# Scale rounds over all partitions and over pairs of tiles, and one more wait for GpSimd, in a two-layer feed-forward kernel

### What does this kernel compute?

```python
# layer 0: hidden 1792, rank 4
def _anemll_linear(x, w, su, sv):
    w_eff = w * (su @ sv)
    return jnp.einsum('bsh,oh->bso', x, w_eff)
a = _anemll_linear(x, gate_w, gate_su, gate_sv)
b = _anemll_linear(x, up_w, up_su, up_sv)
d = jax.nn.silu(a) * b
return _anemll_linear(d, down_w, down_su, down_sv)
# layer 1: Wg, Wu, Wd = dequant(q, s), one scale for each output row and 128 inputs
gate_score = jax.nn.silu(jnp.einsum('bsh,ih->bsi', x, Wg))
intermediate = gate_score * jnp.einsum('bsh,ih->bsi', x, Wu)
return jnp.einsum('bsi,hi->bsh', intermediate, Wd)
# whole: x = x + ffn0(cond0(x)); x = x + ffn1(cond1(x))
```

### What does the change do?

`pack_short` gets a copy for each net, `pack_short[:, n]`, with zeros in all partitions but the quarter of net n: GpSimd clears it ahead of the packing transfers, and VectorE fills three quarters with three operations instead of one over all. The paired gate/up rounds and all down rounds now contract over all 128 partitions; the single gate/up rounds stay on a quarter. The down tiles 1 and 2 become a pair, with a round of four and one of three matmuls of 256 columns, the second one placed between the two token halves of tile 0; VectorE multiplies the two tiles by halves. In the last net GpSimd's low part of unit u-1 waits for VectorE's half product of unit u.

```diff
-PAIR_FIRST = (2, 4)
+PAIR_FIRST = {"gate_up": (2, 4), "down": (1,)}
...
-        pack_short = place("pack_short", [P, H], F32R, at["pack"] + 4 * F1)
+        pack_short = place("pack_short", [P, 3, H], F32R, at["pack"] + 4 * F1)
...
+        def starts_pair(ph, j):
+            return ph.prep == "scale" and j in PAIR_FIRST[ph.kind]
         def before_pair(ph, j):
-            return is_seven(ph) and j + 1 in PAIR_FIRST
+            return starts_pair(ph, j + 1)
+        def down_blocks(part):
+            return range(HK) if part == 0 else range(HK, ACT_TILES)
...
# GpSimd
             nc.gpsimd.memset(pack_raw[:, :], 0.0).then_inc(pack_zero, 1)
+            nc.gpsimd.memset(pack_short[:, :, :].bitcast(F32), 0.0).then_inc(pack_zero, 1)
...
                     if j > 0:
+                        pool.wait_ge(half_done[0], halves_done(u, 0))
                         unit_lo(u - 1)
...
# VectorE, pair_product
+                    if ph.kind == "down":
+                        blocks = down_blocks(part)
+                        raw = raw_weights(ph, j)[:, blocks.start * P:blocks.stop * P].rearrange("p (k n) -> p k n", n=P)
+                        scale = ps_m[:, 0:len(blocks) * 2 * P].rearrange("p (k t n) -> p k t n", t=2, n=P)[:, :, n]
...
# VectorE, pack_short_factors
-                nc.vector.scalar_tensor_tensor(out=pack_short[:, :], in0=short_hi[:, :].bitcast(F32), scalar=sel[:, 3:4],
-                                               in1=short_part[:, :], op0=ALU.mult, op1=ALU.add).then_inc(pack_ready, 1)
+                dve.wait_ge(pack_zero, 2)
+                for n in range(3):
+                    rows = quarter(n)
+                    last = nc.vector.scalar_tensor_tensor(out=pack_short[rows, n, :], in0=short_hi[rows, :].bitcast(F32), scalar=sel[rows, 3:4],
+                                                          in1=short_part[rows, :], op0=ALU.mult, op1=ALU.add)
+                last.then_inc(pack_ready, 1)
...
# VectorE, a tile of down
-                    if nxt is not None and nxt.prep != "split":
+                    if before_pair(ph, 2 * i + jj):
+                        for part in range(2):
+                            pair_product(ph, 2 * i + jj + 1, part)
+                    elif nxt is not None and nxt.prep != "split" and not starts_pair(ph, 2 * i + jj):
                         tile_product(nxt, ni, njj)
...
# TensorE, scales (single rounds)
-                            last = nc.tensor.matmul(ps[:, q * P:(q + 1) * P], pack_short[quarter(g), k * P:(k + 1) * P],
+                            last = nc.tensor.matmul(ps[:, q * P:(q + 1) * P], pack_short[quarter(g), g, k * P:(k + 1) * P],
                                                     pack_long[quarter(g), cols], start=True, stop=True)
                 else:
-                    ks = range(k_count(ph))
-                    for k in sorted(ks, key=lambda k: (k % HK, k)):
-                        rows = quarter(2 + k // HK)
-                        last = nc.tensor.matmul(ps[:, k * P:(k + 1) * P], pack_long[rows, (ph.first + k) * P:(ph.first + k + 1) * P],
-                                                pack_short[rows, j * P:(j + 1) * P], start=True, stop=True)
+                    for k in range(k_count(ph)):
+                        last = nc.tensor.matmul(ps[:, k * P:(k + 1) * P], pack_long[:, (ph.first + k) * P:(ph.first + k + 1) * P],
+                                                pack_short[:, 2, j * P:(j + 1) * P], start=True, stop=True)
...
# TensorE, pair_scales
+                if ph.kind == "down":
+                    for n, k in enumerate(down_blocks(part)):
+                        last = nc.tensor.matmul(ps_m[:, n * 2 * P:(n + 1) * 2 * P], pack_long[:, (ph.first + k) * P:(ph.first + k + 1) * P],
+                                                pack_short[:, 2, j * P:(j + 2) * P], start=True, stop=True)
+                    last.then_inc(m_ready, 1)
+                    return
...
-                        last = nc.tensor.matmul(ps_m[:, to:to + 2 * P], pack_short[quarter(g), row:row + P],
-                                                pack_long[quarter(g), cols], start=True, stop=True)
+                        last = nc.tensor.matmul(ps_m[:, to:to + 2 * P], pack_short[:, g, row:row + P], pack_long[:, cols], start=True, stop=True)
...
# TensorE, the token halves c of down tile o
                             down_base(ph, o, c).then_inc(down_ready, 1)
+                            if c == 0 and before_pair(ph, o):
+                                pair_scales(ph, o + 1, 1)
```

More of the change, by code:

```diff
@@ L124, in plan_scales @@
         while j < ph.tiles:
-            if ph.kind == "gate_up" and j in PAIR_FIRST:
+            if j in PAIR_FIRST[ph.kind]:
                 scales[ph.name, j], scales[ph.name, j + 1] = Scales(m, done, done + 3), Scales(m, done, done + 4)
@@ L1316, in pair_product @@
                         dve.wait_ge(raw_in[raw_of[ph.name, j].slot], raw_count(ph, 0, j))
-                    raw = raw_weights(ph, j).rearrange("p (g h kn) -> p g h kn", g=2, h=2)[:, :, part].rearrange("p g (k n) -> p g k n", n=P)
-                    scale = ps_m[:, :].rearrange("p (g k t n) -> p g k t n", g=2, t=2, n=P)[:, :, :, n]
+                    if ph.kind == "down":
+                        blocks = down_blocks(part)
+                        raw = raw_weights(ph, j)[:, blocks.start * P:blocks.stop * P].rearrange("p (k n) -> p k n", n=P)
+                        scale = ps_m[:, 0:len(blocks) * 2 * P].rearrange("p (k t n) -> p k t n", t=2, n=P)[:, :, n]
+                    else:
+                        raw = raw_weights(ph, j).rearrange("p (g h kn) -> p g h kn", g=2, h=2)[:, :, part].rearrange("p g (k n) -> p g k n", n=P)
+                        scale = ps_m[:, :].rearrange("p (g k t n) -> p g k t n", g=2, t=2, n=P)[:, :, :, n]
                     nc.vector.tensor_tensor(raw, raw, scale, ALU.mult).then_inc(w_prod, 1)
@@ L1603, in seven_tile @@
                         pair_product(ph, j + 1, 0)
-                elif q > 0 and j not in PAIR_FIRST:
+                elif q > 0 and not starts_pair(ph, j):
                     tile_product(ph, 0, j + 1)
@@ L2140, in step @@
                             pair_scales(ph, 2 * i + jj + 1, 0)
-                        elif not (is_seven(ph) and 2 * i + jj in PAIR_FIRST):
+                        elif not starts_pair(ph, 2 * i + jj):
                             scales(nxt, ni, njj)
```

### Where does the old version spend its time?

One profiled execution on the slowest core, in us unless ns is written; L12 is line 12 of the kernel. 1 busy time (PEld: TensorE's weight loads), 2 busy tenths in 40 slices (PEclk: granted clock), 3 DMA queues, 4 the chain that ended last, 5 costly groups with the idle time before them and its releaser, 6 DMA issues.

```text
span 629.2 us, 8094 instructions
## 1 busy us (share of the span) xinstructions
PE 620.3 (99%) x2964; PEld 497.5 (79%) x2964; DVE 449.6 (71%) x540; ACT 315.2 (50%) x418; POOL 245.9 (39%) x197
## 2 busy tenths in 40 slices
PE   8999999999999999999999999999999999999996
PEld 6788888787778876787887777878788888788885
DVE  4475554644458999775347887645779998999987
ACT  5665524343634444442114454334657887478860
POOL 3670020000000007651024575530003998959986
PEclk9999999999999999999999999999999999999999
DMA  8750022201022113211202101242222121322203
GB/s 255 180 151 27 25 93 81 68 7 39 21 74 67 35 33 119 84 59 59 67 21 80 53 15 60 66 80 68 80 87 81 63 68 54 102 67 81 71 0 134
DMA packets 24474, 45.19 MB, mean 72 GB/s; under 512 B 9972, under 2 KB 12020, under 8 KB 24372
## 3 DMA queue, kind: packets, MB, share of 16 engines
q1 hardware_dynamic: 21972, 40.80, 20.9%
q0 software_dynamic: 2176, 3.36, 2.0%
q10 hardware_dynamic: 288, 0.52, 0.2%
HBM read 40.74 MB, written 2.10 MB: 68 GB/s over the span
## 4 chain that ended last, share of the span: by engine, by line
PE 87%; DVE 5%; ACT 3%; issue 2%; POOL 1%; DMA 0%; DVEq 0%
PE ps_down L1852 7%; PE ps_down L1853 7%; PE ps_down L1854 7%; PE ps_up L1852 4%; PE ps_up L1853 4%; PE ps_up L1854 4%; PE ps_gate L1852 3%; PE ps_gate L1853 3%; PE ps_gate L1854 3%; PE ps_m L2034 3%; PE ps_m L2035 3%; PE ps_gate L2034 3%; PE ps_up L2034 3%; PE ps_down L2034 3%; PE ps_down L2035 3%; PE ps_gate L2035 3%
## 5 line engine op out<-in xcount | busy, mean ns | idle before, releaser
L813 POOL TENSOR_TENSOR act_lo<-up,act_hi 128x512 fp32r<-128x512 f32 x14 | 18.6, 1326 | 191.9 <-ACT act_hi L1091 191.9
L1852 PE MATMUL ps_down<-act_hi,w_hi 128*128 128x512 f32 (+1 forms) x180 | 71.2, 396 | 0.0
L1853 PE MATMUL ps_down<-act_lo,w_hi 128*128 128x512 f32 (+1 forms) x180 | 70.3, 391 | 0.0
L1854 PE MATMUL ps_down<-act_hi,w_lo 128*128 128x512 f32 (+1 forms) x180 | 70.1, 389 | 0.0
L849 POOL TENSOR_TENSOR up_sum<-up_sum,up_more 128x1024 f32<-128x1024 f32 x14 | 33.8, 2412 | 64.5 <-DVE up_more L1418 64.5
L1302 DVE TENSOR_TENSOR w_lo<-w_raw,w_hi 128x512 fp32r<-128x512 f32 (+4 forms) x41 | 44.3, 1081 | 17.4 <-ACT w_hi L920 12.3
L920 ACT ACTIVATE w_hi<-w_raw 128x1024 fp32r<-128x1024 f32 (+4 forms) x30 | 27.0, 900 | 43.8 <-DVE w_raw L1309 22.0
L1852 PEld LDWEIGHTS ps_down<-act_hi,w_hi 128*128 128x128 f32 (+1 forms) x180 | 33.8, 188 | 7.8 <-issue 0.4
L1854 PEld LDWEIGHTS ps_down<-act_hi,w_lo 128*128 128x128 f32 (+1 forms) x180 | 33.8, 188 | 7.2
L1302 DVE TENSOR_TENSOR b_rows<-b_raw,b_hi 32x1024 fp32r<-32x1024 f32 (+2 forms) x23 | 25.4, 1104 | 19.2 <-ACT b_rows L938 12.0
L1853 PEld LDWEIGHTS ps_down<-act_lo,w_hi 128*128 128x128 f32 (+1 forms) x180 | 33.8, 188 | 6.7
(11 more groups left out here) (295 smaller groups left out, 1786.1 us busy)
## 6 DMA issues: line engine op xcount, KB each, us to landing
w_int<-in_ffn_gu SPq DMA_DIRECT2D x14, 512.0 KB, 3.5
w_raw<-in_cond_gu SPq DMA_DIRECT2D x9, 512.0 KB, 3.5
w_raw<-in_ffn_gu SPq DMA_DIRECT2D x9, 512.0 KB, 3.5
w_raw<-in_ffn_dn SPq DMA_DIRECT2D x8, 448.0 KB, 3.3
w_int<-in_ffn_dn SPq DMA_DIRECT2D x8, 448.0 KB, 3.1
xp<-in_x SPq DMA_DIRECT2D x8, 256.0 KB, 5.0
w_raw_third<-in_ffn_gu SPq DMA_DIRECT2D x4, 512.0 KB, 3.5
xp<-in_x SPq DMA_DIRECT2D x1, 2048.0 KB, 9.6
```

What stands on the lines that cost most here:

```text
L1852: nc.tensor.matmul(ps[0:m, :], w_hi[0:r, s, cols], rhs_hi(k, r), start=start and n == 0, stop=False)
L1853: nc.tensor.matmul(ps[0:m, :], w_hi[0:r, s, cols], rhs_lo(k, r), start=False, stop=False)
L1854: last = nc.tensor.matmul(ps[0:m, :], w_lo[0:r, s, cols], rhs_hi(k, r), start=False, stop=stop and n == len(ks) - 1)
```

### How fast was the old version?

| what | value |
|---|---|
| median of 3 runs | 631.33 us (631.0 to 631.62) |
| the profiled execution's own time | 630.82 us |
| its span | 629.2 us |
| PE busy | 620.3 us (99%) |
| DVE / ACT / POOL busy | 449.6 (71%) / 315.2 (50%) / 245.9 (39%) us |
| share of PE in the chain that ended last | 87% |
| PE clock granted | 9 tenths or more in all 40 slices |
| starts of two neighbouring 512-column matmuls of L1980 and L1981 in steady running | 222.12 and 222.35 us |
| short matmuls of 128 columns, gate/up (L1894) and down (L1900) | 48 and 56 |
| short matmuls of 256 columns (L1912) | 32 |
| GpSimd low part in the last net (L861) | started 496.05 us, took 2.88 us |
| VectorE half product in the same unit (L1426) | started 495.95 us, took 0.70 us |
| GpSimd waits for ScalarE's gate in the next unit (L856) | 0.74 us |

### Did it help?

The kernel needs nearly the same time, 0.27% less.

The changed kernel takes 629.72 us (median of 10 runs, 629.12 to 631.27), against 631.27 us for the kernel before in the same 10 rounds. The medians differ by 1.6 us. The ratio is 0.9973, 95% interval [0.9963, 0.9984]: faster by 1.7 us by the ratio, 1.0 to 2.3 by its interval. 627.3 us was forecast, with a range that ended at 629.4.

A forecast was written before the change was run, and what follows sets the result against it. TensorE, busy 99% of the span, was taken to bound the kernel. Savings of 1.9, 1.5 and 1.0 us made 4.4 us, less 0.4 us for stalls: 627.3 us, range 625.6 to 629.4.

The forecast's parts named there:

- two of its three gains: Three savings in layer 0's gated net: paired gate/up rounds 1.9 us, down pairs 1.5 us, single down rounds 1.0 us.
- The other two gains of the sum: Eight paired gate/up rounds saving 1.9 us and four single down rounds saving 1.0 us.
- TensorE bounds the net, so shorter rounds shorten the whole.: Layer 0's gated net: TensorE, busy 99% of the span, hardly waits, so a shorter round shortens the whole.
- Two rounds of each down phase become seven matmuls of 256 columns: 1.5 us.: Each down phase: two rounds (1.56 us) become seven 256-column matmuls (0.80 us), together 1.5 us.
- The 0.4 us set aside for stalls: Taken off the gain for small stalls, as down tile 1's second scales now follow tile 0's first token half.
- Four single down rounds lose the pauses of the quarter form: 1.0 us.: Single down rounds: lose only the pauses on entering and leaving quarter-partition form, about 0.25 us each, 1.0 us.
- The forecast's own rival: Full-partition 128-column matmuls run at a multiple of column time; ends near 633; slower by over 0.2% given 0.05.
- a stall of the down pair: The rival's other half: the new down pair stalls TensorE by over a microsecond in both phases.
- Eight paired gate/up rounds fall from 0.70 to 0.46 us: 1.9 us.: Paired gate/up rounds of layer 0's gated net: each falls from 0.70 to about 0.46 us, 1.9 us.
- GpSimd's wait is worth nothing.: Last net: GpSimd's low part starts some 0.6 us later, within its 0.74 us wait for the gate: no effect.

### Why the prediction missed: two of its three gains were hardly there

The sign was right, the size was not: 4.0 us were forecast and 1.6 measured (629.72 against 631.27 us, ratio 0.9973, interval [0.9963, 0.9984]). The main cause of the gain is the down pair: its rounds fall from 3.17 to 1.68 us in the traces. With the pair alone undone the kernel is no longer faster than before (ratio 0.9991, [0.9973, 1.0009]), and TensorE's way through the gated net of layer 0, from the first scale round to the second tile of the last net, takes 289.07 us, against 287.47 with the pair and 289.26 before. With the pair as the only rounds over all partitions it takes 287.96 us. Whole launches scatter too much to show this by themselves: that last kernel measured a ratio of 0.9991 ([0.9973, 1.0010]) with GpSimd's wait and 0.9979 ([0.9959, 0.9999]) without it. The other two gains of the sum, 2.9 us together, came to 0.4 us in the rounds.

- **TensorE bounds the net, so shorter rounds shorten the whole.** True where VectorE has slack, and false in the stretch before 250 us. There TensorE already waited 1.02 us for VectorE, which the forecast passed over as part of 99% busy. Rounds that end earlier only lengthened this wait, to 1.19 us, and the round started at the same distance from the first one as before. With four VectorE operations ahead of it halved, 1.09 us of that stretch went away and the kernel took 628.52 us.
- **Two rounds of each down phase become seven matmuls of 256 columns: 1.5 us.** Right: 1.49 us by the rounds, 1.60 us by the way through the net with the pair undone. The pair gains because its matmuls are half as many for the same columns. The 0.4 us set aside for stalls was not needed here: the low part of down tile 1 ended at 295.50 us, near the 295.3 forecast, and TensorE wanted it near 297. It made the miss smaller, by luck.
- **Four single down rounds lose the pauses of the quarter form: 1.0 us. This step failed.** The pauses shrank (the start on entering came 0.23 us behind its neighbour instead of 0.31, the one on leaving 0.28 instead of 0.34), but each matmul became slower, and the round costs 0.79 us either way. Over all partitions seven matmuls of 128 columns took 0.73 us, 0.104 each, and with 64 columns still 0.70: the cost hangs on the matmul and not on its columns. The forecast took 0.25 us of pauses off the round, where the trace has 0.09 on entering and 0.11 on leaving, and kept the quarter form's closer spacing inside it (seven in 0.59 us) for a form that does not have it. That spacing comes from two quarters at work side by side: before, the matmuls of a down round start two and two, less than 0.01 us apart (276.12 and 276.13, 276.29 and 276.29, 276.40 and 276.40). The forecast's own rival had named this, matmuls of 128 columns at a multiple of their column time; its other half, a stall of the down pair, did not come. The weight loads of such a round also follow each other every 0.11 us. The Trainium skill, page "TensorE: Matmul & The Clock Gate", section "LDWEIGHTS (loading the stationary operand)", puts a weight load at its columns divided by 1.2 in nanoseconds, by estimate 107 ns for 128 columns. The measured 0.104 and 0.100 us in the mean of a round, and 0.11 us from its second start on, agree with a round bounded by its weight loads; that they are the cause was not tested with fewer weight columns.
- **Eight paired gate/up rounds fall from 0.70 to 0.46 us: 1.9 us. This step failed twice.** The round that was read, at 222.66 us, held a wait: the matmul behind it took VectorE's low part, ready at 223.06 us, so the round cost 0.71 us before and 0.71 after. Five of the others cost 0.63 us before and 0.48 after, 0.15 us each. Then the two rounds that follow a long row of VectorE work gave back 0.35 us, so that the rounds gained 0.40 us net, and a wait for VectorE at 348 us took 0.10 us of that. With the eight rounds put back into quarters, the kernel took 629.83 us and the way through the net grew by 0.05 us; with the down pair undone and these rounds kept, it was 0.19 us under that of before.
- **GpSimd's wait is worth nothing.** The last net takes 144.45 us after and 144.44 before, and the wait alone on the kernel before makes no difference (ratio 1.0008, [0.9995, 1.0021]). But the step missed what the wait guards. Before, VectorE's half product started 0.02 to 0.12 us ahead of GpSimd's low part in each unit. Without the wait the changed kernel takes 638.86 us: a longer pause of VectorE in one unit (0.65 us for about 0.3) lets GpSimd start first, the product then takes 2.8 us instead of 0.70, and the order stays turned for the five units that are left of the half. With the rounds of gate/up and the single ones of down back in quarters, the kernel has no such pause in that unit, and there the wait could be left out for nothing (630.53 us, ratio 0.9979, [0.9959, 0.9999]). Why VectorE pauses there is open: all five traces whose VectorE program is this one (operand sizes apart) have it, and the five with one of three other VectorE programs have not. One of those three has a pause of the same size in another place, 0.37 us more than elsewhere at 381.35 us. In both places what VectorE had waited for was ready 0.4 us before it went on. That the stream of VectorE's instructions is behind it is a guess.

The Trainium skill, page "Trainium Architecture — The Big Picture", section "What this means for kernel authors", calls the SBUF ports shared by VectorE and GpSimd "an exclusive lock (not a bandwidth split)". The traces agree: whichever two-input operation starts first keeps its time, the product 0.70 us or the low part 2.40, and the other one is longer, 2.87 or 2.8 us. Were the product held up for the whole of a low part that started 0.13 us ahead of it, it would take 2.40 - 0.13 + 0.70 = 2.97 us, an estimate from the traces' own times, 0.15 over the 2.82 measured.

### What carries over to other kernels?

Before a shortened step is summed over its copies, read each copy and the next wait behind it: rounds that saved 0.15 us each brought 0.05 to 0.19 us in all, because waits for VectorE stood behind or ahead of some of them. Here the short matmuls were saved by their number and not by their columns: pairing two tiles in matmuls of 256 columns gained 1.5 us, and another form of the 128-column rounds nothing. Where two engines that share a path start within 0.1 us of each other, a pause of 0.4 us can turn their order; a wait that fixed it cost nothing here and saved the changed kernel 9 us.

### What did the runs show of the hardware?

- A full-partition fp32 matmul with its weight load of 128 columns follows the one before it by 0.11 us at 64 and at 128 columns (0.100 and 0.104 in the mean of a round of seven), by 0.118 at 256 and 0.227 at 512.
- Going from 128-partition matmuls to 32-partition ones and back costs about 0.09 us on entering (0.31 us for 0.23) and 0.11 more on the way out (0.34 us for 0.23). Two 32-partition matmuls on different quarters start less than 0.01 us apart.
- A two-input VectorE operation of 0.70 us takes 2.7 to 2.8 us when a GpSimd one of 2.40 us has started 0.11 to 0.23 us ahead of it; the other way round it is GpSimd's that grows, by 0.47 us. In the one run where the order turned, it stayed so for five units.
- VectorE can go on 0.4 us after its wait has ended instead of 0.05; in ten traces the place of such a pause in the last net went with the VectorE program.
